# Flamingo block on one core: query projection in three float32r terms, denominators copied out of PSUM, and a new plan of desk pieces

**Profile.** The page is one execution under the profiler, slowest core; times in us unless marked ns, Lnnn a source line. Parts: engine busy times, 40 slices in busy tenths (PEclk is TensorE's granted clock), DMA queues, the critical chain, the costliest instruction groups (busy, mean ns, idle before and its releaser), DMA issues.

```text
span 1436.0 us, 20122 instructions
## 1 busy us (share of the span) xinstructions
PE 1297.6 (90%) x7026; PEld 686.4 (48%) x7026; DVE 963.1 (67%) x1278; ACT 596.7 (42%) x717; POOL 930.9 (65%) x407
## 2 busy tenths in 40 slices
PE   5899999999999999999999999999998789599238
PEld 3444444444445445444444545454544334277127
DVE  6766667666766566666666676666767885658982
ACT  3244444444444344444444344444343334247730
POOL 0177787778787777788778777887787787301100
PEclk8999999999999999999999999999999999799669
DMA  4000000000000000000000000000001000000001
GB/s 119 8 4 1 1 12 5 1 1 11 6 2 1 3 15 1 1 1 16 1 1 1 17 1 1 1 16 1 1 1 48 1 1 1 22 0 1 0 0 59
DMA packets 24434, 13.86 MB, mean 10 GB/s; under 512 B 13962, under 2 KB 24076, under 8 KB 24332
## 3 DMA queue, kind: packets, MB, share of 16 engines
q1 hardware_dynamic: 24332, 12.53, 3.2%
HBM read 10.29 MB, written 2.10 MB: 9 GB/s over the span
## 4 chain that ended last, share of the span: by engine, by line
PE 63%; DVE 29%; issue 3%; ACT 2%; POOL 1%; DMA 0%; DVEq 0%; SPq 0%; POOLq 0%
PE scores L970 19%; PE desk L970 17%; PE ob L970 15%; DVE mx L665 11%; PE mb L970 11%; DVE desk L717 8%; DVE lanes L844 1%; POOL psum_p L448 1%; DVE o_sb L720 1%; DVE xacc L701 1%; DVE gate L942 1%; ACT up L624 1%; PE scores L987 1%; DVE gate L915 1%; DVE st L645 1%
## 5 line engine op out<-in xcount | busy, mean ns | idle before, releaser
L448 POOL TENSOR_TENSOR psum_p<-psum_p,ring 128x1024 f32<-128x1024 f32 (+1 forms) x352 | 837.1, 2378 | 168.4 <-ACT ring L545 131.7
L665 DVE TENSOR_REDUCE mx<-mb 128x2 f32<-128x800 f32 x499 | 495.6, 993 | 295.6 <-PE mb L970 295.5
L545 ACT ACTIVATE ring<-scores 128x1024 f32<-128x1024 f32 (+1 forms) x416 | 403.8, 1022 | 398.8 <-PE scores L970 398.8
L970 PE MATMUL ob<-ring,v_pair 128*64 128x512 f32 (+1 forms) x1664 | 405.8, 607 | 0.2 <-ACT o_sb L556 0.2
L970 PE MATMUL mb<-k_hi,q_hi 64*128 64x400 f32 x998 | 214.2, 425 | 39.8 <-DVE mx L665 25.5
L970 PEld LDWEIGHTS mb<-k_hi,q_hi 64*128 64x128 f32 x998 | 93.8, 184 | 265.5 <-DVE mx L665 159.6
L970 PEld LDWEIGHTS ob<-ring,v_pair 128*64 128x64 f32 (+1 forms) x1664 | 103.3, 136 | 193.5 <-issue 141.7
L444 POOL TENSOR_TENSOR psum_p<-ring 128x1024 f32<-128x1024 f32 x32 | 75.5, 2360 | 149.2 <-ACT ring L545 136.6
L970 PE MATMUL scores<-q_hi,d_hi 64*128 64x512 f32 (+1 forms) x832 | 167.0, 397 | 0.0
L970 PE MATMUL scores<-q_hi,d_lo 64*128 64x512 f32 (+1 forms) x832 | 166.1, 394 | 0.0
L970 PE MATMUL scores<-q_lo,d_hi 64*128 64x512 f32 (+1 forms) x832 | 166.1, 394 | 0.0
(11 more groups left out here) (166 smaller groups left out, 1049.7 us busy)
## 6 DMA issues: line engine op xcount, KB each, us to landing
xacc<-in_x SPq DMA_DIRECT2D x4, 512.0 KB, 6.5
out<-xacc SPq DMA_DIRECT2D x4, 512.0 KB, 2.9
v_pair<-in_ctx SPq DMA_DIRECT2D x2, 768.0 KB
w_k<-in_L_xattn_Wk SPq DMA_DIRECT2D x16, 64.0 KB, 2.1
w_q<-in_L_xattn_Wq SPq DMA_DIRECT2D x16, 64.0 KB, 2.0
w_v<-in_L_xattn_Wv SPq DMA_DIRECT2D x16, 64.0 KB, 2.1
w_o<-in_L_xattn_Wo SPq DMA_DIRECT2D x8, 128.0 KB, 2.1
shift<-nmT SPq DMA_DIRECT2D x64, 2.0 KB
```

What stands on the lines that cost most here:

```text
L448: nc.gpsimd.tensor_tensor(acc, acc, ring[0:rows, i % RING, :], ALU.add).then_inc(added, 1)
L545: nc.scalar.activation(ring[0:rows, i % RING, :], sc[i % 2][0:rows, :], ACT.Exp, scale=SCALE)\
L665: nc.vector.tensor_reduce(mx[:, :, j, u], bank[:, :, 0:MPIECES[u][1]], AX.X, ALU.max)\
L970: return nc.tensor.matmul(out_, lhsT, rhs, start=start, stop=stop, skip_group_check=onto)
```

**Starting point.**

| what | us |
|---|---|
| time, median of 3 | 1440.33 (1439.82 to 1441.51) |
| time of the profiled execution | 1437.77 |
| its span | 1436.0 |
| TensorE busy | 1297.6 (90%) |
| VectorE busy | 963.1 (67%) |
| GpSimd busy | 930.9 (65%) |
| ScalarE busy | 596.7 (42%) |
| share of the chain that ended last: TensorE, VectorE | 63%, 29% |
| one row maximum (L665), mean | 0.993, 499 of them |
| one reciprocal of a quarter of a denominator (L717), mean | 0.959, 128 of them |
| one addition of GpSimd (L448), mean | 2.378, 352 of them |

**Reference program.**

```python
x = x + tanh(g_xattn[0]) * attn(layernorm(x), ctx, ctx, Wq, Wk, Wv, Wo)   # x (1, 2048, 256), ctx (1, 1601, 256)
x = x + tanh(g_ffn[0])   * ffn(layernorm(x), w_gate, w_up, w_down)

# attn, 16 heads of 64, all float32:
Q = einsum('bsm,hmd->bhsd', q, Wq); K = einsum('bsm,hmd->bhsd', k, Wk); V = einsum('bsm,hmd->bhsd', v, Wv)
scores = einsum('bhsd,bhtd->bhst', Q, K) / sqrt(64)
O = einsum('bhst,bhtd->bhsd', softmax(scores), V)      # heads side by side, then @ Wo
# ffn (256 -> 768 -> 256): activations rounded to 16 bit, weights to 4 bit in blocks of 32, silu gate
```

**Modification.** The normalised input and the query weights are each split into a float32r high half and a remainder (`xn_hi`, `xn_lo`, `wq_hi`, `wq_lo`), and a Q piece is six float32r matmuls in place of two float32 ones. In the prologue ScalarE writes the high half of all eight turned blocks and VectorE subtracts for the low one. A D piece is copied by ScalarE from the desk bank into `rden`, which frees the bank; VectorE then inverts and multiplies one quarter in each of four double steps, where it did two quarters in each of two, in the bank. The tables with the places of the desk pieces, of the units and of the last window's weight and layernorm work are new, and two more units of the first pair's second chunk are done ahead of the first window.

```diff
-TURNED_AT = [36, 37, 38, 39, 48, 49, 50, 51]
-LAYERNORM_AT = [36, 37, 40, 44, 48, 50]
+TURNED_AT = [26, 30, 32, 34, 36, 38, 46, 47]
+LAYERNORM_AT = [36, 37, 45, 46, 50, 51]
...
-D_AT, OA_AT, OB_AT, T_AT = (2, 14), (6, 18), (8, 20), (9, 21)
-PREP_AT = {0: "V3+", 7: "V0", 10: "K0", 12: "K1", 19: "V1", 22: "K2", 24: "K3",
-           26: "Q0", 33: "V2", 36: "Q1", 38: "Q2", 48: "Q3"}
+D_AT, OA_AT, OB_AT, T_AT = (2, 14), (16, 22), (18, 24), (9, 21)
+PREP_AT = {0: "V3+", 4: "V0", 6: "V1", 8: "V2", 10: "K0", 12: "K1",
+           26: "K2", 30: "K3", 32: "Q0", 36: "Q1", 38: "Q2", 46: "Q3"}
+WQ_HIGH_AT, WQ_LOW_AT = 10, 12
...
-FIRST.update({D_AT[0]: "Q2+", OA_AT[0]: "Q3+"})
+FIRST.update({2: "Q2+", 4: "Q3+", 6: "V0", 8: "V1", OA_AT[0]: "V2"})
...
-TWO_UNITS = [3, 2, 2, 4, 3, 2, 2, 2, 2, 3, 3, 2, 2]
+TWO_UNITS = [2, 3, 3, 2, 2, 2, 2, 3, 3, 2, 2, 3, 3]
 EARLY = sum(TWO_UNITS[-2:])
...
-def quarters_at(d, first=False):
-    return [(c, q) for c in range(1 if first else 0, CHUNKS) for q in range(4)
-            if TT * (c // 2) + D_AT[c % 2] // 2 + q // 2 == d]
+def chunk_ended(d, first, ahead):
+    for c in range(1 if first else 0, CHUNKS):
+        if TT * (c // 2) + D_AT[c % 2] // 2 + ahead == d:
+            return c
+    return None
...
 # ScalarE
+                if k == "D":
+                    chunk = 0 if name.endswith("'") else int(name[1]) + 1
+                    act.wait_ge(desk_full, desk_before(p, name) + 1)
+                    if not (isinstance(p, int) and p == 0 and chunk == 1):
+                        act.wait_ge(o_scaled, p * CHUNKS + (chunk - 1))
+                    nc.scalar.activation(rden[:, :], desk[:, :], ACT.Copy).then_inc(desk_free, 1)
...
+            def q_weights_high(q):
+                act.wait_ge(wq_in, q * 32 + 32)
+                nc.scalar.activation(wq_hi[:, :, :], w_qkv[0][:, :, :], ACT.Copy).then_inc(wq_high, 1)
...
 # VectorE
+            def q_weights_low(q):
+                dve.wait_ge(wq_high, q + 1)
+                nc.vector.tensor_tensor(wq_lo[:, :, :], w_qkv[0][:, :, :], wq_hi[:, :, :].bitcast(F32),
+                                        ALU.subtract).then_inc(wq_low, 1)
+
+            def scale_values(p, c, q):
+                cols, done = slice(q * P, (q + 1) * P), p * CHUNKS + (c - 1)
+                o = o_sb[:, (c - 1) % 2, cols]
+                if q == 0:
+                    dve.wait_ge(desk_free, desk_before(p, "D3'" if c == 0 else f"D{c - 1}") + 1)
+                    dve.wait_ge(o_copied, done + 1)
+                nc.vector.reciprocal(rden[:, cols], rden[:, cols]).then_inc(den_inv, 1)
+                dve.wait_ge(den_inv, done * 4 + (q + 1))
+                op = nc.vector.tensor_tensor(o, o, rden[:, cols], ALU.mult)
+                if q == 3:
+                    op.then_inc(o_scaled, 1)
...
+            def lower_half(n):
+                kt, c = n % 2, n % 8 // 2
+                cols = slice(c * CHUNK, (c + 1) * CHUNK)
+                dve.wait_ge(took_act, n - 3)
+                nc.vector.tensor_tensor(xn_lo[:, kt, cols], quad[n % 4], xn_hi[:, kt, cols].bitcast(F32),
+                                        ALU.subtract).then_inc(took_dve, 1)
...
 # TensorE
-                if k in "QK":
-                    src, w = (xnT, w_qkv[0]) if k == "Q" else (ctxT, w_qkv[1])
...
+                if k == "Q":
+                    cols = slice(n * CHUNK, (n + 1) * CHUNK)
+                    terms = [(w, x_, kt) for kt in range(KT)
+                             for w, x_ in ((wq_hi, xn_hi), (wq_lo, xn_hi), (wq_hi, xn_lo))]
+                    for m, (w, x_, kt) in enumerate(terms):
+                        last = mm(bank[:, :], w[:, kt, :], x_[:, kt, cols], m == 0, m == len(terms) - 1)
```

More of the change, by code:

```diff
@@ L46 @@
 N_TURNED = 24
-ACT_TURNED = [0, 2, 4, 6, 8]
-DVE_TURNED = [n for n in range(N_TURNED) if n not in ACT_TURNED]
 N_WT = 8
@@ L183, in gated_block @@
         pair_buffers(0)
-        xnT = sb("xnT", [P, KT, S])
+        xn_hi = sb("xn_hi", [P, KT, S], F32R)
+        xn_lo = sb("xn_lo", [P, KT, S], F32R)
         ctxT = sb("ctxT", [P, KT, TE])
@@ L190, in gated_block @@
         o_sb = sb("o_sb", [P, 2, CHUNK])
+        rden = sb("rden", [P, CHUNK])
         shift = sb("shift", [P, 2, CHUNK], F32R)
@@ L193, in gated_block @@
         w_qkv = [sb(f"w_{n}", [P, KT, P]) for n in "qkv"]
+        wq_hi = sb("wq_hi", [P, KT, P], F32R)
+        wq_lo = sb("wq_lo", [P, KT, P], F32R)
         w_o = sb("w_o", [P, M])
@@ L257, in gated_block @@
         turned = sem("turned")
+        wq_high, wq_low = sem("wq_high"), sem("wq_low")
+        o_scaled = sem("o_scaled")
         took_act, took_dve = sem("took_act"), sem("took_dve")
@@ L310, in turned_to @@
             kt, c = (n // 4, n % 4) if n < 8 else (n % 2, n % 8 // 2)
-            dst = ctxT if n < 8 else xnT if n < 16 else xq_hi
+            dst = ctxT if n < 8 else xn_hi if n < 16 else xq_hi
             if n < 8 and c == 3:
@@ L378, in window @@
                     sp.dma_start(w_nat[:, FT:2 * FT, :], w_up.rearrange("(j p) m -> p j m", p=P)).then_inc(wf_in[1], 16)
+                send_shift(p, 1)
                 if not first:
@@ L382, in window @@
                     sp.dma_start(w_o[:, :], wo_v[p]).then_inc(wo_in, 16)
-                for c in range(1, CHUNKS):
+                for c in range(2, CHUNKS):
                     send_shift(p, c)
@@ L527, in _ @@
             for name in PROLOGUE:
+                if name == "K1":
+                    q_weights_high(0)
                 if name == "K2":
@@ L534, in _ @@
                 if name == "Q0":
-                    take_turned(8, *turned_to(8))
+                    for n in (8, 9):
+                        take_turned(n, *turned_to(n))
                 desk_piece(-1, name, 0)
+                if name == "Q0":
+                    for n in range(10, 16):
+                        take_turned(n, *turned_to(n))
             def exp(p, i):
@@ L567, in window @@
                         desk_piece(p, order[2 * d], 1 - b)
+                    if d == WQ_HIGH_AT and not last:
+                        q_weights_high(p + 1)
                     if (2 * d + 1) % TT == 0:
@@ L722, in normalise @@
                     op.then_inc(desk_free, 1)
-                elif isinstance(p, int) and p == PAIRS:
+                else:
                     op.then_inc(o_norm, 1)
@@ L765, in _ @@
                 desk_piece(-1, name, 0)
+            q_weights_low(0)
             dve.wait_ge(sd_ready, 1)
@@ L772, in _ @@
                 if j == 7:
-                    take_turned(9, *turned_to(9))
+                    lower_half(8)
+                    lower_half(9)
             for name in ("K2", "K3"):
                 desk_piece(-1, name, 0)
-            for n in range(10, 14):
-                take_turned(n, *turned_to(n))
+            for n in range(10, 12):
+                lower_half(n)
             desk_piece(-1, "Q0", 0)
-            for n in range(14, 16):
-                take_turned(n, *turned_to(n))
+            for n in range(12, 16):
+                lower_half(n)
             for n in range(UNITS):
@@ L793, in window @@
                 for d in range(STEPS // 2):
[L794 to L801, removed]
+                    units = units_of_two(d, last)
                     for chunk, n in units[:1]:
@@ L805, in window @@
                         desk_piece(*held)
-                    if second:
-                        normalise_one()
+                    for q in (1, 2, 3):
+                        c = chunk_ended(d, first, q)
+                        if c is not None:
+                            scale_values(p, c, q)
                     for chunk, n in units[1:3]:
@@ L811, in window @@
                         desk_piece(p, order[2 * d], 1 - b)
-                    normalise_one()
+                    c = chunk_ended(d, first, 0)
+                    if c is not None:
+                        scale_values(p, c, 0)
                     for chunk, n in units[3:]:
                         unit_max(p * CHUNKS + chunk, n, False)
-                    if not second:
-                        normalise_one()
+                    if d == WQ_LOW_AT and not last:
+                        q_weights_low(p + 1)
                     held = (p, order[2 * d + 1], 1 - b) if 2 * d + 1 in order else None
@@ L823, in window @@
                             second_layernorm(range(2 * half, 2 * half + 2), p, f"Ob{half // 2}")
-                if last:
-                    desk_piece(*held)
             dve.wait_ge(tg_ready, 1)
@@ L972, in copied_out @@
             def copied_out(n):
-                if n in ACT_TURNED:
-                    pe.wait_ge(took_act, ACT_TURNED.index(n) + 1)
+                if n < 8 and n % 2 == 0:
+                    pe.wait_ge(took_act, n // 2 + 1)
                 else:
-                    pe.wait_ge(took_dve, DVE_TURNED.index(n) + 1)
+                    pe.wait_ge(took_dve, n // 2 + 1 if n < 8 else n - 3)
             def turn(n):
@@ L999, in desk_piece @@
```

(21 more changed lines are left out.)

**Estimate beforehand.** TensorE was taken to bound the steady windows, busy 667 of 680 us. The sum was 1440.3 - 15.5 - 2 - 2 + 3.5, about 1424 us, 8 times in 10 between 1416 and 1432.

**Outcome.** Run time went up by 9.2%.

The changed kernel takes 1573.47 us (median of 4, 1568.23 to 1576.39) against 1440.18 before. The ratio is 1.092, with a 95% interval of 1.0888 to 1.0951: 9% slower, about 133 us. The profiled execution is the fastest of the four, 1568.23 us, with a span of 1566.4.

The account below looks back on a forecast made before the run.

Parts of the forecast that it names:

- hardly changes: Last window: VectorE's total work hardly changes, GpSimd at 122 of 160 us paces the end; fewer quarter waits, minus 2 us.
- a ScalarE copy only frees the bank sooner: Steady windows: desk bank free after one copy of about 0.6 us, not two double steps of reciprocals; new plan minus 2.
- The strongest way to the other side: Windows: TensorE stalls on `mb` and the bank, 2.5 us more in each of eight; about 1447 us; slower given 0.03.
- The gain of the float32r pieces: Windows: six matmuls take 1.39 us against 1.91 a piece, gaining 0.52 us; thirty pieces give minus 15.5 us.
- The prologue: Before the windows: subtractions and low half plus 3 us, early units plus 1, Q0 and Q1 partly back; summed as 3.5.
- the forecast had 4: Windows: minus 2 us from the new plan in the steady ones, minus 2 from fewer quarter waits in the last.

**Why the prediction was wrong.**

The prediction was 1424 us, faster; the kernel took 1573.47, 9% slower.

**The main cause.** The change moves the denominators from a PSUM bank to SBUF, so that the multiply of a quarter reads both of its operands from SBUF. Such a multiply waits until GpSimd's running addition of 128x1024 elements is over: 115 of 124 began during an addition, and all 115 ended about 0.15 us after its end. The multiply took 0.289 us before and 1.714 in the mean after, 177 us of VectorE more in all. The row maxima stand behind it in VectorE's order, and TensorE stands behind the maxima. TensorE's idle time behind them rose from 25.5 to 121.2 us, and after such gaps its granted clock fell (0.55 in one stretch), so that its busy time rose by 21.7 us as well (1319.3 us, against 1275.0 with the multiply exchanged). In the changed kernel with that one multiply exchanged for an operation of the same width with one SBUF input (a reduction), the time was 1426.78 us, a ratio of 0.9928 (0.9905 to 0.9951) to the kernel before. With GpSimd's additions cut to 8 columns the multiply took 0.292 us in SBUF and the kernel 1408.28. With the copy alone put into the kernel before, at the old places, it took 1535.3 in its one run. The rule of the Trainium skill ("SBUF — State Buffer", Who interferes with whom) on two SBUF inputs beside a GpSimd instruction that reads SBUF is what these runs show.

**The step that failed** was that VectorE's total work "hardly changes", and that a ScalarE copy only frees the bank sooner. The wait of the multiply had no term in the sum; the runs show it at 177 us of VectorE and about 147 us of the kernel. The work was counted by instructions and columns. It was not asked where each operand lies afterwards and which engine is in SBUF at that moment. The profile before had both facts: GpSimd busy for 930.9 us in additions of 2.378 us, and a multiply whose second operand was `desk`. It also had the wait itself, in the last window, where VectorE works on the FFN weights in SBUF (answer for the tile `w_nat` of the kernel before; minimum, median and maximum in ns):

```profile
L744 DVE TENSOR_TENSOR w_nat<-w_nat,winv x4: 948/1710/2685, 1113.1 to 1157.6; 128x768 f32<-128x768 f32 x4
L747 DVE TENSOR_SCALAR w_nat<-w_nat x4: 550/1866/2750, 1119.0 to 1165.2; 128x768 f32<-128x768 f32 x4
```

The same two operations on `wd_nat`, after GpSimd's additions are over, took 0.949 to 0.951 and 0.550 to 0.552 us, and with GpSimd's additions cut to 8 columns they took 0.948 to 0.949 and 0.549 to 0.559 us on `w_nat`.

**The strongest way to the other side** was seen as TensorE stalling on `mb` behind VectorE, which is how the loss arrives. But it was priced at 2.5 us a window, from the pile-up of a K piece, a quarter and three maxima. The first six windows grew by 17.4 us each in the mean. With the multiply exchanged, that same pile-up was still there and the six windows together were 11.4 us shorter than before, so the reason given for the stall was not the cause.

**The gain of the float32r pieces** was mis-sized. Six matmuls were priced at 0.23 us each, 1.39 us, and a piece (one projection of 512 queries) at 0.52 us less than before. It takes 1.60 us from its start to the next matmul (0.35 us after its first matmul, 0.33 after its last), and gains 0.31 us: the forecast set the whole float32 piece, 1.91 us with such a 0.1 us at either end (0.53, 0.43, 0.43 and 0.52 us between its instructions), against six bare distances. That makes 9.3 us for thirty pieces instead of 15.5. With the float32r queries alone in the kernel before, at the old places, the time was 1436.47 us, a ratio of 0.9991 (0.9973 to 1.0008): the prologue took 2.2 us back, and the low half of the query weights, another operation with two SBUF inputs, took 2.04 us in the median where it takes 0.42 without GpSimd.

**What held.** The prologue grew by 3.5 us, as forecast. In the profiled executions the six windows and the last stretch, with the multiply exchanged, were 11.4 and 8.6 us shorter than before. The shorter pieces there are worth 8.1 and 1.2 us of it, and the rest, 10.7 us, belongs to the new plan and the early release of the bank together, most of it in the last window; the forecast had 4. By the medians it is less, about 5 us: the kernel with the multiply exchanged was 11.0 us faster than before, the prologue and the FFN took 3.6 us back, and the pieces gave 9.3 of the 14.6. That the time without the wait, 1426.78 us, lies near 1424 is partly luck, since the term of the pieces was 6 us too large. About 1 us of that came back because the new plan gave more than forecast, and 2.4 us because the kernel before was itself faster beside these runs (1437.75 us against 1440.18).

**What to carry to other kernels.**

Before an operand is moved from PSUM to SBUF to free a bank, look at which VectorE operations then read two operands from SBUF, and at what GpSimd is doing meanwhile: each of them can wait for the rest of a GpSimd instruction that reads SBUF too, however short it is itself. One SBUF input is no safe sign of the contrary: the reduction never waited here, but the one-input `TENSOR_SCALAR` on `w_nat` took up to 2.750 us in place of 0.55. In an ordered stream the price is not the wait of that operation but that of everything behind it, down to TensorE's gaps and its clock. The sign in a profile is an operation whose minimum is unchanged while its median is many times larger, and whose ends follow the ends of GpSimd's instructions at a fixed distance.

**What the runs showed of the hardware that was not expected.**

- Against these multiplies the wait is one-sided: GpSimd's additions kept their mean (2.370 us, 2.378 before), and where they follow each other they stand 0.14 us apart with or without a multiply between them, while multiplies took up to 2.450 us. But GpSimd waits too when VectorE is ahead with a longer instruction: in the kernel before, five additions of the last window took 2.88 to 3.20 us, one of them (3.02 us) began 0.18 us after a `w_nat` multiply of 0.95 us had begun at 1118.17.
- A multiply that starts just as an addition ends, with the next one close behind, is not held: 0.29 us at 545.38, in the kernel with the copy alone.
- An operation with one SBUF input can wait as well: `TENSOR_SCALAR` on 128x768 elements took 0.55 us without GpSimd's additions and up to 2.750 us beside them, while the reduction of 128x128 stayed at 0.289 or less.
- A group of six float32r matmuls of 128x512 among the windows' matmuls of 64 rows or 64 columns costs 1.60 us and not six times 0.23: about 0.1 us more on either side. A float32 group of the same form has the same 0.1 us on either side.
